# Routed FFN with dense row tiles: queue order of the row loads, sorting between the shared tiles, a zero fill in three short parts, one of three weight loads issued by ScalarE

## The chip, the core and the metric

The program runs on one core of one Trainium2 chip. The metric is the device time of one execution in microseconds. Everything is float32.

## What is computed

A decoder of six stages adds to `x` (4 sequences of 512 tokens, 512 channels): a gated linear attention layer with its own FFN, a context mixing, a low-rank FFN, a delta-rule attention, a cross attention and, last, a mixture of experts. The change lies in the last stage and in one helper that earlier stages call. The last stage in the reference, cut:

```python
x = x + _L1_ffn_ref(_layernorm(x), gate_w, w1, w2, w3, sw1, sw2, sw3, expert_bias)

xf = x.reshape(T, dim)                       # T = 2048, dim = 512
scores = softmax(xf @ gate_w)                # E = 8 experts
_, sel = top_k(scores + expert_bias, 2)
top_scores = take_along_axis(scores, sel)
order = argsort(sel.reshape(-1), stable=True)
token_idx = order // 2
routed_in = xf[token_idx] * top_scores.reshape(-1)[order][:, None]
h = silu(ragged_dot(routed_in, w1, counts)) * ragged_dot(routed_in, w3, counts)   # 448 hidden
routed_out = ragged_dot(h, w2, counts)
out = silu(xf @ sw1) * (xf @ sw3) @ sw2      # shared expert, all tokens
out = out.at[token_idx].add(routed_out)
```

## The kernel before

`expert_ffn` (L1936) is one block in which each engine runs its own program; semaphores join them.

**Sorting.** For each of four batches of 512 tokens VectorE normalises (`ln_stats`, `ln_norm`), TensorE transposes (`ln_turn`, L1911) and multiplies by the gate (L2126), ScalarE copies the transposes (`ln_evac`, L1920) and takes the exponentials (L2157), and VectorE picks two experts per token (`choose`, L2179). TensorE then counts the tokens ahead in the same expert (`rank`), VectorE makes the row numbers and the scaled rows (`send`, L2234), and GpSimd scatters the rows into the DRAM tensor `rows_in` with 32 indirect DMAs (L2351). `rows_in` has room for all tokens in each expert, 80 tiles of 256 rows, and is filled with zeros beforehand by `clear_rows` (L1923), ten DMAs of 4 MB that SyncE issues near the start of the program, in a block of its own. After all four batches `tiles_of` finds which expert each of 23 row tiles belongs to (`teu`) and where it lies (`rtu`).

**Tiles.** The work is 31 tiles of 256 rows: 3 tiles of the shared expert (`FIRST = 3`), 23 routed tiles, and 5 more shared ones. A tile is an `up` (L2097: w1 and w3, joined by a SiLU on ScalarE, L2175, and a product on VectorE, L2332) and a `down` (L2111: w2). A routed tile also needs its rows (`e_xr`) turned by eight transposes (`turn`, L2080). TensorE's order is

```python
for n, (s, i) in enumerate(TILES):
    if n + 1 < len(TILES) and (nx := TILES[n + 1][1]) is not None:
        turn(pe, nx)
    up(pe, n)
    if n >= 1:
        down(pe, n - 1)
```

Weights and rows have two slots each. SyncE's queue loads a routed tile `i` as w1, w3, rows, w2, after it has seen that the `up` of tile `i - 2` is done and that its `turn` is; it then stores the results of tile `i - 2` (L2049):

```python
sp.wait_ge(Se["ex_h"], 2 * FM * (n - 1))
sp.wait_ge(Se["ex_tr"], 2 * (i - 1))
ex = sp.value_load(teu[0:1, i:i + 1], ...)            # L2033
sp.dma_start(w1[slot]...)                             # L2034
sp.dma_start(w3[slot]...)                             # L2036
rt = sp.value_load(rtu[0:1, i:i + 1], ...)            # L2041
sp.dma_start(xr[:, slot, :, :], row_tile(C.rows_in, rt))   # L2042
```

**End.** The results lie in `rows_out`. GpSimd gathers them with 32 indirect DMAs into 16 buffers (L2362), VectorE adds them to `x` (L2323) after the last tile, and SyncE stores `x`.

Of the kernel before, what the change touches and what calls it, by code (L numbers as in the profile page):

```python
# [15 lines left out]
ALU = mybir.AluOpType  # L16
ACT = mybir.ActivationFunctionType
AX_X = mybir.AxisListType.X
F32 = mybir.dt.float32
# [159 lines left out]

def gla_layer(nc, C, W):  # L180
# [10 lines left out]
    with ExitStack() as ctx:  # L191
# [20 lines left out]
        with ctx2:  # L212
# [51 lines left out]
            clear_rows(nc, C)  # L264
# [5 lines left out]
            with nc.Fori(0, B) as b:  # L270
# [244 lines left out]
                with nc.Block() as blk:  # L515
# [40 lines left out]
                    def _(pe):  # L556
# [6 lines left out]
                        for j in range(TJ):  # L563
# [13 lines left out]
                         (w2[:, :, :], rows(W["L0_attn_W2"]))], "g_ld")  # L577
        with nc.Fori(0, B) as b:
# [154 lines left out]
def low_rank_ffn(nc, C, W):  # L733
# [3 lines left out]
    with ExitStack() as ctx:  # L737
        def sb(name, shape, dt=F32):
# [30 lines left out]
                         (iota[:, :], everywhere(W["c_iota"]))], "f_ld")  # L769
        with nc.Block() as blk:  # L770
# [776 lines left out]

def cross_attention(nc, C, W):
# [323 lines left out]
LN_ALL = ["ln_var", "ln_rstd", "ln_xn", "ln_tr", "ln_ev"]  # L1872


def ln_stats(dve, C, S, b):

    for j in range(TJ * b, TJ * b + TJ):
        dve.bn_stats(C.st[:, j % TJ, :], C.x[:, j, :])
    dve.drain()
    for j in range(TJ * b, TJ * b + TJ):  # L1880
        dve.bn_aggr(C.mva[:, j, :], C.st[:, j % TJ, :])
    dve.drain().then_inc(S["ln_var"], 1)


def ln_rstd(act, C, S, b):

    cs = slice(TJ * b, TJ * b + TJ)
    act.wait_ge(S["ln_var"], b + 1)
    act.activation(C.rstda[:, cs], C.mva[:, cs, 1], ACT.Ln, bias=C.eps5[:, 0:1])
    act.drain()  # L1890
    act.activation(C.rstda[:, cs], C.rstda[:, cs], ACT.Exp, scale=-0.5)
    act.drain().then_inc(S["ln_rstd"], 1)


def ln_norm(dve, C, S, b, xn):

    dve.wait_ge(S["ln_rstd"], b + 1)
    for j in range(TJ * b, TJ * b + TJ):
        dve.tensor_scalar(xn(j), C.x[:, j, :], C.mva[:, j, 0:1], C.rstda[:, j:j + 1],
                          ALU.subtract, ALU.mult).then_inc(S["ln_xn"], 1)  # L1900


def ln_turn(pe, C, S, b, xn):

    for k in range(KD):
        if b >= 2:
            pe.wait_ge(S["ln_ev"], KD * (b - 2) + k + 1)
        if k == 0:
            pe.wait_ge(S["ln_xn"], TJ * b + TJ)
        for j in range(TJ):  # L1910
            mm = pe.transpose(C.ps[:, 4 * (b % 2) + k, P * j:P * j + P], xn(TJ * b + j)[:, P * k:P * k + P],  # L1911
                              C.ident[:, :])
        mm.then_inc(S["ln_tr"], 1)


def ln_evac(act, C, S, b, xT):

    for k in range(KD):
        act.wait_ge(S["ln_tr"], KD * b + k + 1)
        act.copy(xT[:, k, L * b:L * b + L], C.ps[:, 4 * (b % 2) + k, :]).then_inc(S["ln_ev"], 1)  # L1920


def clear_rows(nc, C):  # L1923


    with nc.Block() as blk:
        @blk.sync
        def _(sp):
            into = C.rows_in.rearrange("(c p n) d -> c p (n d)", p=P, n=16)
            for c in range(C.n_row_tiles // 8):  # L1930
                sp.dma_start(into[c].rearrange("p (n d) -> p n d", d=D // 2),
                             C.zero[:, :].unsqueeze(1).broadcast_to((P, 32, D // 2))
                             ).then_inc(C.cleared, 16)


def expert_ffn(nc, C, W):  # L1936
# [8 lines left out]
    FIRST = 3  # L1945
    TILES = [(s, None) for s in range(FIRST)] + [(None, i) for i in range(NR)] + [(s, None) for s in range(FIRST, NS)]
    TURN = 2 * FIRST - 1
    x, ps, ident = C.x, C.ps, C.ident
    with ExitStack() as ctx:
        def sb(name, shape, dt=F32):  # L1950
            return ctx.enter_context(nc.sbuf_tensor("e_" + name, shape, dt))

        S = Signals(nc, ctx, LN_ALL + ["e_ld", "e_sw", "e_sc", "e_scc", "e_max", "e_exp", "e_sel", "e_rank", "e_pos",
                                       "e_row", "e_cnt", "e_cntc", "e_te", "e_gat", "e_sct0", "e_sct1", "e_sct2", "e_sct3"])
# [9 lines left out]
        eoff = sb("eoff", [P, E])  # L1964
# [15 lines left out]
        gatu = sb("gatu", [P, 2, NT], U32)  # L1980
# [7 lines left out]
        tbm = sb("tbm", [P, NR])  # L1988
        teu = sb("teu", [P, NR], U32)
        rtu = sb("rtu", [P, NR], U32)  # L1990
# [8 lines left out]
        hT = sb("hT", [FP, 2, FM, TS])  # L1999

# [3 lines left out]
        def place(n):  # L2004

            s, i = TILES[n]
            return FIRST + i if i is not None else n

        def row_tile(t, value):
            return t.rearrange("(t j p) d -> p t j d", p=P, j=2)[:, bass.ds(value, 1)].rearrange("p t j d -> p (t j) d")  # L2010
# [3 lines left out]
        with nc.Block() as blk:  # L2014
            @blk.sync
            def _(sp):
# [8 lines left out]
                for i in range(NR):  # L2025
                    n = FIRST + i
                    slot = i % 2
                    if i == 0:
                        sp.wait_ge(S["e_te"], 1)
                    if i >= 2:  # L2030
                        sp.wait_ge(Se["ex_h"], 2 * FM * (n - 1))
                        sp.wait_ge(Se["ex_tr"], 2 * (i - 1))
                    ex = sp.value_load(teu[0:1, i:i + 1], min_val=0, max_val=E - 1)  # L2033
                    sp.dma_start(w1[slot][:, :, :], W["L1_ffn_w1"][bass.ds(ex, 1)].rearrange("a (k p) n -> p (a k) n", p=P)  # L2034
                                 ).then_inc(Se[f"ex_w13_{slot}"], 16)
                    sp.dma_start(w3[slot][:, :, :], W["L1_ffn_w3"][bass.ds(ex, 1)].rearrange("a (k p) n -> p (a k) n", p=P)  # L2036
                                 ).then_inc(Se[f"ex_w13_{slot}"], 16)
                    if i == 0:
                        for r in range(4):
                            sp.wait_ge(S[f"e_sct{r}"], 16 * 2 * TJ)  # L2040
# [431 lines left out]
```

## Time and profile before

| | |
|---|---|
| median of 3 runs | 7551.54 us (7551.35 to 7556.9) |
| profiled execution, its own time | 7563.8 us |
| its span in the trace | 7562.0 us |
| mean granted TensorE clock over the span | 0.873 of full speed |
| TensorE busy with matmuls | 5835.5 us, 77% |
| VectorE, ScalarE, GpSimd busy | 3222.1, 2437.6, 1800.5 us |

The times below come from the one profiled execution and count from the start of its span. A matmul that the program writes once shows as two in the trace (an `up` is 32 in the program and 64 in the trace). "Idle before" is the time for which an engine had nothing running, with the work that ended it behind the arrow. PEclk is the clock granted to TensorE, 1.00 for 2.4 GHz.

### The profile page before, as it was taken

Reading aid. Unit: us, or ns where it says so; the run is one execution under the profiler, and the core shown is the slowest. Engines: PE = TensorE matmul, PEld = TensorE weight load, DVE = VectorE, ACT = ScalarE, POOL = GpSimd, SP = SyncE. Lnnn points to the kernel's source line nnn. Section 1 sums busy time; section 2 is a strip of 40 time slices with the busy share of each in tenths; the row PEclk is TensorE's granted clock in tenths of the full one; section 3 lists DMA queues with packets and bytes.
Section 4 is the critical chain, followed back from the end, with each engine's and each line's share of the span. In section 5 each row is a group of like instructions: output and inputs, shape, how many; then the busy total and the mean of one; then the engine's idle time right before and its main releaser. Section 6 shows DMA issues by size and latency. Waiting matters only on the chain. (4 is left out here: it accounts for less than half of the span.)

```text
span 7562.0 us, 97958 instructions
## 1 busy us (share of the span) xinstructions
PE 5835.5 (77%) x35290; PEld 3949.0 (52%) x35290; DVE 3222.1 (43%) x6176; ACT 2437.6 (32%) x5843; POOL 1800.5 (24%) x2548
## 2 busy tenths in 40 slices
PE   0887769876768888888888888888688778666668
PEld 0554434333436666666666666666465456544445
DVE  0444431112335555555555555555556556300002
ACT  0444421111134444444444444444333334100000
POOL 0221210000014444444444444444000000100001
PEclk9888889987879888889989888988889899788889
DMA  8000010000000000000000000000100000233332
GB/s 270 1 0 0 0 46 0 0 7 20 4 15 13 13 13 13 13 13 13 13 7 12 13 13 13 13 13 13 34 4 1 4 4 1 97 102 102 105 104 81
DMA packets 177436, 227.76 MB, mean 30 GB/s; under 512 B 34128, under 2 KB 132432, under 8 KB 174928
## 3 DMA queue, kind: packets, MB, share of 16 engines
q1 hardware_dynamic: 155472, 195.50, 7.9%
q0 software_dynamic: 5120, 16.78, 0.7%
q10 hardware_dynamic: 16400, 9.44, 0.5%
q8 instruction: 293, 4.80, 0.3%
q14 instruction: 151, 1.24, 0.1%
HBM read 154.98 MB, written 66.72 MB: 29 GB/s over the span
## 5 line engine op out<-in xcount | busy, mean ns | idle before, releaser
L1035 PE MATMUL ps<-d_xT,d_wqkv 128*128 128x512 f32 x1536 | 722.3, 624 | 0.0
L1418 POOL TENSOR_TENSOR d_KQ<-d_KQ,d_dec 128x256 f32<-128x256 f32 x896 | 603.2, 694 | 182.3 <-PE ps L1259 112.9
L1170 DVE SCALAR_TENSOR_TENSOR d_conv<-d_raw,d_cw,d_conv 128x512 f32<-128x512 f32 x576 | 591.1, 1026 | 57.8 <-issue 24.7
L1195 POOL TENSOR_TENSOR d_M<-d_M,d_dec 128x512 f32<-128x512 f32 x64 | 100.9, 1606 | 2113.2 <-ACT d_dec L1128 2113.2
L1259 PE MATMUL ps<-d_KQ,d_kS 128*64 128x64 f32 (+1 forms) x5120 | 429.4, 265 | 174.3 <-POOLq L1421 113.8
L1259 PEld LDWEIGHTS ps<-d_KQ,d_kS 128*64 128x64 f32 (+1 forms) x5120 | 398.4, 177 | 204.9 <-POOLq L1421 134.2
L1035 PEld LDWEIGHTS ps<-d_xT,d_wqkv 128*128 128x128 f32 x1536 | 305.1, 201 | 380.4 <-issue 376.6
L1332 DVE TENSOR_TENSOR d_M<-ps,d_maskf 128x256 f32<-128x256 f32 x448 | 189.3, 423 | 513.7 <-PE ps L1259 499.1
L1861 ACT ACTIVATE a_pr<-ps,a_nm 128x496 f32<-128x496 f32 (+1 forms) x512 | 237.8, 469 | 362.7 <-DVEq L1820 359.4
L2097 PE MATMUL ps<-e_xs,e_w 128*112 128x256 f32 x1472 | 354.2, 405 | 0.0
L2332 DVE TENSOR_TENSOR e_hT<-e_sl,ps 112x256 f32<-112x256 f32 x124 | 52.1, 421 | 707.4 <-PE ps L2097 707.2
L2097 PEld LDWEIGHTS ps<-e_xs,e_w 128*112 128x112 f32 x1472 | 282.3, 193 | 67.5 <-issue 0.5
L1385 ACT ACTIVATE d_Y<-ps,d_rowm 128x256 f32<-128x256 f32 x256 | 121.7, 479 | 604.8 <-PE ps L1279 604.8
L1419 POOL TENSOR_TENSOR d_kS<-d_kS,d_dec 128x256 f32<-128x256 f32 x448 | 311.6, 696 | 0.0
L596 PE MATMUL ps<-g_xT,g_w 128*128 128x512 f32 x704 | 305.4, 596 | 4.2 <-PEq L113 4.2
L1743 PE MATMUL ps<-a_kT,a_qT 128*128 128x512 f32 x512 | 291.1, 654 | 7.5 <-PEq L54 7.5
L1846 POOL TENSOR_TENSOR a_o<-a_o 128x512 f32<-128x512 f32 x16 | 20.2, 1262 | 1076.3 <-DVE a_o L1807 1076.3
L2362 POOL DMA_INDIRECT e_xn<-rows_out,e_gatu x32 | 32.9, 1029 | 970.1 <-DMA rows_out<-e_rows 892.9
L138 PE MATMUL ps<-ident,g_xr 128*128 128x128 f32 x128 | 27.9, 409 | 303.1 <-DVE g_xr L130 303.1
L355 PE MATMUL ps<-ga_qb,ga_kS 128*128 128x256 f32 x896 | 230.1, 414 | 36.1 <-ACTq L425 34.9
L2080 PE MATMUL ps<-ident,e_xr 128*128 128x128 f32 x184 | 43.4, 414 | 271.4 <-DMA e_xr<-rows_in 271.4
L1167 DVE TENSOR_SCALAR d_conv<-d_raw,d_cw 128x512 f32<-128x512 f32 x192 | 136.9, 713 | 258.2 <-ACT d_raw L1101 234.3
(433 smaller groups left out, 12333.4 us busy)
## 6 DMA issues: line engine op xcount, KB each, us to landing
e_w<-in_L_ffn_w SPq DMA_DIRECT2D x69, 896.0 KB, 7.6
rows_in<-zero SPq DMA_DIRECT2D x10, 4096.0 KB, 29.3
d_M<-scratch SPq DMA_DIRECT2D x16, 1024.0 KB, 4.9
e_xr<-rows_in SPq DMA_DIRECT2D x23, 512.0 KB, 8.4
rows_out<-e_rows SPq DMA_DIRECT2D x23, 512.0 KB, 6.4
g_w<-in_L_attn_W SPq DMA_DIRECT2D x2, 2816.0 KB, 19.8
d_wqkv<-in_L_attn_Wq SPq DMA_DIRECT2D x17, 256.0 KB, 3.2
d_wqkv<-in_L_attn_Wk SPq DMA_DIRECT2D x17, 256.0 KB, 3.8
```

What stands on the lines that cost most here:

```text
L355: mm = pe.matmul(ps[:, pair_bank(u, l, c // 2), a:a + 256], kS[:, u, P * c:P * c + P], qb[:, u, c, :, :].rearrange("p i t -> p (i t)"), st ...
L596: mm = pe.matmul(ps[:, 2 * (m % 2) + n, :], w[:, k, P * m:P * m + P], xT[:, k, :], start=(k == 0), stop=(k == KD - 1))
L1035: mm = pe.matmul(ps[:, u % 3, :], wqkv[:, n, k, :], xT[:, k, L * b:L * b + L], start=(k == 0), stop=(k == KD - 1))
L1167: dve.tensor_scalar(out, raw[:, u % 3, 3:3 + L], cw[:, n, bass.ds(h, 1), 3], None, ALU.mult)
L1170: dve.scalar_tensor_tensor(out, raw[:, u % 3, t:t + L], cw[:, n, bass.ds(h, 1), t], out, ALU.mult, ALU.add)
L1259: mm = pe.matmul(bank[r, :, r.start // 2:r.stop // 2], kS[:, cc + r.start:cc + r.stop], t2, start=True, stop=True)
L1332: dve.tensor_tensor(second(M_[:, cs, :], w), packed(bank[:, :, 0, :], w), packed(maskf[:, l, :].unsqueeze(1).broadcast_to((P, TJ, 64)), w) ...
L1418: pool.tensor_tensor(kq2[:, q], kq2[:, q], D1.broadcast_to((P, nblk, w)), ALU.mult)
L1419: pool.tensor_tensor(kf, kf, D2.broadcast_to((P, nblk, w)), ALU.mult)
L1743: pe.matmul(ps[:, i % 3, :], qT[:, h % 4, h // 4, P * j:P * j + P], kT[:, h // 4, :], start=True, stop=True).then_inc(Sh["h_s"], 1)
L1861: act.activation(pr[:, i % 3, a:z], ps[:, i % 3, a:z], ACT.Exp, bias=nm[:, 1, h, s:s + 1], scale=float(HD) ** -0.5, accum_out=sm[:, j % 2, ...
L2097: mm = pe.matmul(ps[0:FP, 2 * (c % 2) + q, 0:TS], wt[:, k, FP * m:FP * m + FP], rhs, start=(k == 0), stop=(k == KD - 1))
```

## The change

- `rows_in` shrinks from 80 tiles of 256 rows to the 23 that are in use, each expert's rows starting at its first tile. A token's row number is therefore known only after the counts of all batches, so all 32 scatters come after `tiles_of`, and `posu` serves the gathers too (`gatu`, `rtu` and `eoff` go).
- `clear_rows` is split into three DMAs (4.2, 4.2 and 3.7 MB), each in a block of its own: one where the ten were, one after the weight load of the first layer's FFN, one after the weight load of the low-rank FFN.
- The sorting is woven between the first shared tiles; `FIRST` is 5. In the diff, `gate_weights` and the loop with `silus` are ScalarE's, `scored` and `gathered` VectorE's (`scored` comes after each product of tiles 2 and 3). The rows are scaled and scattered during tiles 2 and 3. The transposes, gates, ranks and counts take turns in two PSUM banks.
- Of a routed tile, SyncE issues the rows first, then w1, then w2 of the tile before; ScalarE looks up the expert itself and issues w3, after the SiLUs of tile `i - 2`.
- TensorE's order in a tile is `up(n)`, `turn` of the next, `down(n - 1)`.
- VectorE adds the gathered rows of the first 12 token tiles before the last `down`'s result.

```diff
+def clear_rows(nc, C, part):
+    with nc.Block() as blk:
+        @blk.sync
+        def _(sp):
+            n = 2048 if part < 2 else 23 * 256 - 4096
+            into = C.rows_in[2048 * part:2048 * part + n].rearrange("(p n) (h e) -> p (n h) e", p=P, h=2)
+            sp.dma_start(into, C.zero[:, :].unsqueeze(1).broadcast_to((P, n // 64, D // 2))).then_inc(C.cleared, 16)
...
-            for c in range(C.n_row_tiles // 8):
-                sp.dma_start(into[c].rearrange("p (n d) -> p n d", d=D // 2),
-                             C.zero[:, :].unsqueeze(1).broadcast_to((P, 32, D // 2))
-                             ).then_inc(C.cleared, 16)
...
-    FIRST = 3
+    FIRST = 5
...
+                for i in range(2, NR):
+                    ex.append(sp.value_load(teu[0:1, i:i + 1], min_val=0, max_val=E - 1))
+                    sp.wait_ge(Se["ex_h"], 2 * FM * (FIRST + i - 1))
+                    sp.wait_ge(Se["ex_tr"], 2 * (i - 1))
+                    rows_of(i)
+                    up_weights(i, ex[i])
+                    if i >= 3:
+                        sp.wait_ge(Se["ex_y"], 2 * (FIRST + i - 2))
+                    down_weights(i - 1, ex[i - 1])
+                    if i >= 3:
+                        results_of(i - 3)
...
+                for b in (0, 1):
+                    normed(b)
+                    gate(b)
+                up(0)
+                for b in (2, 3):
+                    normed(b)
+                    gate(b)
+                rank(0)
+                rank(1)
+                up(1)
+                down(0)
+                rank(2)
+                rank(3)
+                count()
+                for n in range(2, LAST + 1):
+                    up(n)
+                    if n < LAST and TILES[n + 1][1] is not None:
+                        turn(TILES[n + 1][1])
+                    down(n - 1)
+                down(LAST)
...
+                def gate_weights(i):
+                    slot = i % 2
+                    if i == 0:
+                        act.wait_ge(S["e_te"], 1)
+                    ex = act.value_load(teu[0:1, i:i + 1], min_val=0, max_val=E - 1)
+                    if i >= 2:
+                        act.wait_ge(Se["ex_h"], 2 * FM * (FIRST + i - 1))
+                    act.dma_start(w3[slot][:, :, :], W["L1_ffn_w3"][bass.ds(ex, 1)].rearrange("a (k p) n -> p (a k) n", p=P)
+                                  ).then_inc(Se[f"ex_w13_{slot}"], 16)
...
+                for n in range(2, LAST + 1):
+                    silus(n)
+                    if n == 2:
+                        gate_weights(0)
+                        gate_weights(1)
+                    if TILES[n][1] is not None and TILES[n][1] + 2 < NR:
+                        gate_weights(TILES[n][1] + 2)
+                    if n < LAST and TILES[n + 1][1] is not None:
+                        turned(TILES[n + 1][1])
...
+                def scored(q):
+                    for j, r in PAIRS[4 * q:4 * q + 4]:
+                        if r == 0:
+                            if j >= 4:
+                                dve.wait_ge(S[f"e_sct{j % 4}"], 16 * (j // 4))
+                            op = dve.tensor_scalar(rows_[:, j % 4, :], xn[:, j, :], s2[:, j, 0:1], None, ALU.mult)
+                        else:
+                            if j % 2 == 0:
+                                dve.drain()
+                            op = dve.tensor_scalar(xn[:, j, :], xn[:, j, :], s2[:, j, 1:2], None, ALU.mult)
+                        op.then_inc(S["e_row"], 1)
...
+                    added(n - 1)
+                    if n == LAST:
+                        dve.drain()
+                        for t in range(NT - 4):
+                            gathered(t)
+                added(LAST)
...
-                    pool.wait_ge(S["e_pos"], b + 1)
+                pool.wait_ge(S["e_te"], 1)
```

How the instructions stand on SyncE's queue, in the middle of the routed tiles: one tile before the change (`e_w_0` and `e_w_1` are the weight slots, the first two loads of a tile being w1 and w3, the 112x4x512 one w2).

```order
L2033 TENSOR_LOAD e_teu
L2033 ISA x2
L2034 ISA
L2034 DMA e_w_1<-in_L_ffn_w 128x4x448
L2036 DMA e_w_1<-in_L_ffn_w 128x4x448
L2041 TENSOR_LOAD e_rtu
L2041 ISA x2
L2042 ISA
L2042 DMA e_xr<-rows_in 128x2x512
L2045 DMA e_w_1<-in_L_ffn_w 112x4x512
L2049 DMA rows_out<-e_rows 128x2x512
```

The same place after the change, one tile:

```order
L2038 TENSOR_LOAD e_teu
L2038 ISA x2
L2019 DMA e_xr<-rows_in 128x2x512
L2010 ISA
L2010 DMA e_w_1<-in_L_ffn_w 128x4x448
L2015 DMA e_w_0<-in_L_ffn_w 112x4x512
L2024 DMA rows_out<-e_rows 128x2x512
```

An `ISA` row is register work. The rows moved from third to first, w3 left the queue, the second look-up went, and w2 is now that of the tile before (the other slot).

TensorE, from the start of the stage to the first routed tile. Before:

```order
L1911 MATMUL ps<-ident,e_xn 128x128 x16
L2065 MATMUL ps<-e_sel,e_tri 128x32
L2067 MATMUL ps<-e_csx,ones 128x32
L2126 MATMUL ps<-e_gw,e_xT 128x8 x16
L2065 MATMUL ps<-e_sel,e_tri 128x32
L2067 MATMUL ps<-e_csx,ones 128x32
L2131 MATMUL ps<-e_csx,ones 128x8
L2097 MATMUL ps<-e_xT,e_w_2 112x256 x64
L2111 MATMUL ps<-e_w_2,e_hT 128x512 x8
L2080 MATMUL ps<-ident,e_xr 128x128 x8
```

After (the rows from the second gate on):

```order
L2086 MATMUL ps<-e_gw,e_xT 128x8 x16
L2134 MATMUL ps<-e_xT,e_w_2 112x256 x32
L2075 MATMUL ps<-ident,e_xn 128x128 x16
L2086 MATMUL ps<-e_gw,e_xT 128x8 x16
L2075 MATMUL ps<-ident,e_xn 128x128 x16
L2086 MATMUL ps<-e_gw,e_xT 128x8 x16
L2094 MATMUL ps<-e_sel,e_tri 128x32
L2096 MATMUL ps<-e_csx,ones 128x32
L2094 MATMUL ps<-e_sel,e_tri 128x32
L2096 MATMUL ps<-e_csx,ones 128x32
L2134 MATMUL ps<-e_xT,e_w_2 112x256 x32
L2148 MATMUL ps<-e_w_2,e_hT 128x512 x8
```

Where all `up`s stood behind the last count (L2131), one now stands between the gates of batches 1 and 2, and one behind the second rank; transposes of rows (L2115, not in the piece) come behind `up(4)` instead of ahead of `up(2)`.

ScalarE, one routed tile after the change (before, its rows were the two copies and the four SiLUs alone):

```order
L2214 ACTIVATE e_sl<-ps 112x256 x4
L2195 TENSOR_LOAD e_teu
L2195 ISA x2
L2198 ISA
L2198 DMA e_w_0<-in_L_ffn_w 128x4x448
L2206 COPY e_xs<-ps 128x512 x2
```

The look-up and the issue of w3 stand between the SiLUs of a tile and the copies of the next tile's transposes.

## Rows read from the trace of the kernel before

**Rows 1.** The page's first line.
```profile
span 7562.0 us, 97958 instructions
```
**Rows 2.** The page's costliest groups: busy, mean ns | idle before, releaser.
```profile
L2080 PE MATMUL ps<-ident,e_xr 128*128 128x128 f32 x184 | 43.4, 414 | 271.4 <-DMA e_xr<-rows_in 271.4
```
**Rows 3.** Timeline of SyncE's queue near the start: start us, us, what.
```profile
46.57 105.78 SPq L1931 DMA_DIRECT2D rows_in<-zero  x10
```
**Rows 4.** Line 1931 by itself: duration ns min/median/max, first and last start.
```profile
L1931 SPq DMA_DIRECT2D rows_in<-zero x10: 654/12022/12468, 46.6 to 140.3; - x10
```
**Rows 5.** Timeline behind the zero fill: VectorE's first instruction.
```profile
153.05 0.17 DVE L268 TENSOR_SCALAR ga_bkgn<-ga_bkg 128x4 f32<-128x4 f32 x1 [130.64 <-PEq L1926]
```
**Rows 6.** Timeline of the sorting, from the last stage's first instruction.
```profile
6437.05 0.07 DVE L2283 MEMSET e_csx<- 128x8 f32 x1 [1.05 <-PEq L54]
...
6444.04 3.65 PE L1911 MATMUL ps<-ident,e_xn 128*128 128x128 f32 x16 [8.95 <-DVE e_xn L1899]
...
6447.15 1.28 ACT L1891 ACT_TABLE_LOAD   x1
...
6448.74 2.05 ACT L1920 COPY e_xT<-ps 128x512 f32<-128x512 f32 x4
...
6450.94 6.69 PE L2126 MATMUL ps<-e_gw,e_xT 128*128 128x8 f32 x32 [3.26 <-ACT e_xT L1920]
...
6463.79 1.91 DVE L1899 TENSOR_SCALAR e_xn<-x,mva,rstda 128x512 f32<-128x512 f32 x4
...
6531.77 0.17 DVE L2240 COPY e_cnt<-ps 128x8 f32<-128x8 f32 x1 [1.23 <-PE ps L2131]
...
6538.20 11.42 PE L2097 MATMUL ps<-e_xT,e_w 128*112 128x256 f32 x40 [6.48 <-issue]
```
**Rows 7.** The chain that ended last, one routed tile: start us, us, what.
```profile
6953.64 8.79 DMA e_xr<-rows_in
6962.47 1.97 PE ps L2080 x8
6964.44 14.97 PE ps L2097 x64
6979.41 6.88 PE ps L2111 x16
...
7000.06 1.97 PE ps L2080 x8
```
**Rows 8.** The same chain, a tile whose rows lay ready.
```profile
6577.69 13.81 PE ps L2097 x64
6591.50 6.87 PE ps L2111 x16
6598.37 0.88 PE ps L2080 x8
```
**Rows 9.** Timeline of SyncE's queue, the first weight load of that tile.
```profile
6950.68 0.37 SPq L2034 DMA_DIRECT2D e_w<-in_L_ffn_w  x1
```
**Rows 10.** Line 2042 by itself: from issue to landing.
```profile
DMA to landing us min/median/max: 3.5/8.4/9.6
```
**Rows 11.** Windows: us, busy (count) PE, PEld, DVE, ACT, POOL, PEclk, DMA share, GB/s.
```profile
6990.00:7391.00 401.00, 257.24 (x949) 182.62 (x950) 31.91 (x63) 29.73 (x66) 0.00 (x0) 0.81 0.31 103
7391.00:7530.00 139.00, 138.77 (x517) 92.69 (x515) 21.04 (x41) 9.20 (x24) 15.17 (x16) 1.00 0.16 49
6948.77:6962.47 13.70, 0.00 (x0) 0.00 (x1) 0.69 (x1) 0.00 (x0) 0.00 (x0) 0.65 0.85 277
```
**Rows 12.** Timeline of GpSimd during the scatters of the third batch.
```profile
6521.24 0.96 POOL L2351 DMA_INDIRECT rows_in<-e_rows,e_posu  x1 [0.30 <-issue]
```
**Rows 13.** Line 2351 by itself: from issue to landing.
```profile
DMA to landing us min/median/max: 2.7/2.7/6.3
```
**Rows 14.** The chain that ended last, TensorE's last work.
```profile
7516.04 13.75 PE ps L2111 x32
```
**Rows 15.** Timeline of VectorE behind it.
```profile
7530.59 13.76 DVE L2323 TENSOR_TENSOR x<-x,e_xn 128x512 f32<-128x512 f32 x20
```

More of the change, by code:

```diff
@@ L2062, in _, with ready, normed @@
             def _(pe):
[L2063 to L2065 removed]
+                def ready(item):
+                    n = MISC.index(item)
+                    if n >= 2:
+                        sem, count = evicted(MISC[n - 2])
+                        pe.wait_ge(S[sem], count)
+                    return ps[:, BANK[item], :]
+                def normed(b):
+                    for k in range(KD):
+                        bank = ready(("T", b, k))
+                        if k == 0:
+                            pe.wait_ge(S["ln_xn"], TJ * b + TJ)
+                        for j in range(TJ):
+                            mm = pe.transpose(bank[:, P * j:P * j + P], xn_of(TJ * b + j)[:, P * k:P * k + P], ident[:, :])
+                        mm.then_inc(S["m_made"], 1)
@@ new lines, in gate @@
+                def gate(b):
+                    bank = ready(("G", b))
+                    pe.wait_ge(S["m_act"], evicted(("T", b, KD - 1))[1])
+                    if b == 0:
+                        pe.wait_ge(S["e_ld"], 4 * 16)
+                    for j in range(TJ):
+                        for k in range(KD):
+                            t = TJ * b + j
+                            mm = pe.matmul(bank[:, E * j:E * j + E], xT[:, k, P * t:P * t + P], gw[:, k, :],
+                                           start=(k == 0), stop=(k == KD - 1))
+                    mm.then_inc(S["m_made"], 1)
@@ L2129, in _ @@
-                pe.wait_ge(S["e_sel"], B)
-                rank(pe, B - 1)
-                pe.matmul(ps[:, 2, 0:E], C.ones[:, :], csx[:, NT, :], start=True, stop=True).then_inc(S["e_cnt"], 1)
-                pe.wait_ge(S["e_cntc"], 1)
-                pe.wait_ge(S["e_pos"], B)
-                pe.wait_ge(S["e_sw"], 3 * 16)
-                for n, (s, i) in enumerate(TILES):
-                    if n + 1 < len(TILES) and (nx := TILES[n + 1][1]) is not None:
-                        turn(pe, nx)
-                    up(pe, n)
-                    if n >= 1:
-                        down(pe, n - 1)
@@ L2166, in turned, with silus @@
                                  ).then_inc(Se["ex_xt"], 1)
-                for n in range(len(TILES)):
-                    if n + 1 < len(TILES) and (nx := TILES[n + 1][1]) is not None:
-                        turned(nx)
+                def silus(n):
                     for c in range(FM * n, FM * n + FM):
```

381 lines of the change are left out of this document (178 added, 203 removed).

## The prediction

> **What bounds the kernel now.** I read the page first: TensorE is busy for 77% of a span of 7562.0 us [rows 1], so the question is where the other 23% lies and who holds it. Of the page's costliest groups one speaks of a wait and not of work: the transposes of the routed rows take 43.4 us, and TensorE stood idle for 271.4 us ahead of them, all of it until a row load had landed [rows 2]. That sent me to three places.
>
> The routed tiles, in the chain that ended last: a tile goes from transpose to transpose in 7000.06 − 6962.47 = 37.59 us, of which the load of the rows is 8.79 us and the matmuls 1.97 + 14.97 + 6.88 = 23.82 [rows 7]. TensorE is thus idle for 13.77 us per tile. In that idle time SyncE first issues w1 [rows 9], then w3 and a second look-up, and the rows only 3 us later, so they land behind both weights. A tile whose rows lay ready costs 13.81 + 6.87 + 0.88 = 21.56 us for the same instructions [rows 8]: after idle time the clock stands at its lower level for a while (0.81 over the routed tiles, 1.00 where TensorE never stops [rows 11]).
>
> The sorting: from the stage's first instruction at 6437.05 to the first `up` at 6538.20 are 101.15 us in which no tile is worked on [rows 6].
>
> The start: ten zero fills keep SyncE from 46.57 to 152.35 [rows 3]. One alone takes 0.654 us to issue, most take 12 us [rows 4], because the queue takes no more than the transfers ahead of it let go. The block's end holds everyone: VectorE's next instruction starts at 153.05 [rows 5].
>
> **The zero fill.** One fill issued into an empty queue: 0.65 us plus the 0.70 us from the last issue to VectorE's start [rows 3 to 5]. From 46.57 to 153.05 are 106.48; with one fill 1.35: saves 105.1. The two new blocks cost the same 1.35 each if the queue is empty there, 2.7. Their transfers (the first's ten move 42 MB in 106 us, so 4.2 MB some 11 us, an estimate) lie under stages that load nothing in that time. Net **102.4 us**. Bounds: 12 us more for each if an issue waited as the median did [rows 4], so 78 to 105.
>
> **The sorting.** I follow the new order from the stage's first instruction at 0, with today's durations [rows 6]. Transposes start at 7.0 today; the statistics of batch 1 now come ahead of the normalisation, I take 8. Transposes 3.65, the last copy 0.6 and the gate 6.69 make 11: the first gate ends at 19. ScalarE then takes the reciprocal root of batch 2 (two table loads of 1.28 and two short activations, 3.2) before it copies batch 1, whose last two transposes wait for that (3.4): gate at 25.8, ends at 32.5. `up(0)` follows. It starts cold, 14.97 [rows 7]: 47.5. `choose(0)` (6.2 from the gate's end, 6457.63, to the normalisation at 6463.79) lies beside it. Then the last product and normalisation of batch 2, 2.4; transposes, copy, gate, 11; the root and normalisation of batch 3, 5.2; again 11: 77.1. `choose(1)` 6.2 and the rank 1.3 (an estimate from the 1.23 us wait at 6531.77): 84.6. `up(1)`, cold, 14.97, with `choose(2)` beside it, and `down(0)` 6.87: 106.5. The addition 0.8, `choose(3)` 6.2, rank and count 2 (an estimate): 115.5. So `up(2)` starts at about **116**, 15 us later than today's first `up`, but two `up`s and a `down` are done. Every edge is a hand-over that I priced from similar ones, so 106 to 136.
>
> **The tiles.** Left from there: one cold `up` 14.97, 28 warm ones of 13.81, 30 `down`s of 6.87, 23 transposes of 0.88: 14.97 + 386.7 + 206.1 + 20.2 = 628.0. TensorE ends at 744. Today it ends at 7516.04 + 13.75 − 6437.05 = 1092.7 [rows 6, 14]. Gain **348.7 us**.
>
> That needs every load to hide. After the change the rows of tile `i` are issued when `up(i − 2)` ends and needed 0.88 + 6.87 + 13.81 = 21.6 us later; w1 and w3 are needed 8 us after that. Today the slowest row load behind two weights lands in 9.6 us [rows 10]. The traffic of a whole tile (3 x 0.92 + 2 x 0.52 = 3.8 MB) went through in the 13.70 us from 6948.77 on, at a DMA share of 0.85 [rows 11], well under 21.56. SyncE's later waits in an iteration (the `down` and the copy of tile `i − 3`) fall about 8 us after the `up`, so the next rows are not held back. ScalarE's look-up and its issue of w3 I cost at nothing: they are hidden by the 6.87 us of the `down` that separates the transposes from the `up` that needs their copies. SyncE needed 2.96 us from w1 at 6950.68 to the rows at 6953.64, an issue and a look-up [rows 7, 9]; were the cover gone, that would be 23 x 3 = 69 us.
>
> The first routed tile is tight. Today 6.4 us lie between the count's copy and the first `up`, for about the arithmetic that now makes `teu` and the row numbers [rows 6]; I take 6, so 122. The first scaled row follows at 123; 32 scatters at 0.96 + 0.30 [rows 12] take 40.3; landing 2.7 to 6.3 [rows 13]; a row load alone 3.5 [rows 10]: 170 to 174. TensorE comes to that transpose at 116 + 14.97 + 6.87 + 13.81 + 6.87 + 13.81 = 172.3. I charge **2 us**, 0 to 8. VectorE's waits for free row buffers are behind GpSimd's pace there, and each chunk's product goes ahead of the rows, so `up(2)` and `up(3)` should keep their pace.
>
> **The end.** VectorE starts to add gathered rows at 7530.59 today [rows 15], 0.8 us after TensorE's end, and from there 31.4 us are left: GpSimd's second 16 gathers, their landing, the last store. Now these start after the last but one `down`'s result, 6.87 us earlier: **7 us** (0 if the last additions wait for TensorE after all, 8).
>
> **The sum.** 102.4 + 348.7 + 7 − 2 = 456.1. The profiled execution took 7563.8 us, 1.8 more than its span: 7107.7. The median of the runs shown is 12.3 us lower than that execution, so I subtract 12.3: **7095.4, say 7096**. A measurement of this kernel tells 0.2% (15 us) from no change.
>
> **A rule that speaks against it.** The scatters now fall beside VectorE's products and scalings. Today the scalings of the rows already lie beside scatters, which keep their 1.26 us [rows 12], so I charge nothing. The Trainium skill, "SBUF — State Buffer", "Who interferes with whom", says that some VectorE copies and scalings take a port pair that GpSimd also needs, and that GpSimd then blocks for the whole instruction and writes its DMA descriptors late. The trace of before, with its 1.26 us, does not show it.
>
> **Rivals.**
> - *The routed tiles still wait, for another load.* For: 3.8 MB must pass in 21.56 us instead of 37.59, and two queues now share the engines, so a row load can sit behind weights after all. Against: rows 10 and 11. With half of the wait left a tile costs 23.82 + 6.9 = 30.7, 23 x 9.1 = 210 more: 7306. Chance 0.08.
> - *The scatters are held up by VectorE.* For: VectorE has far more to do beside them than today. Against: rows 12. GpSimd blocked for all of VectorE's work in tiles 2 and 3, 32 scalings at a quarter of the 1.91 us that four normalisations of the same shape take [rows 6] and 12 products and additions at most at a twentieth of 13.76 us each [rows 15], 15.3 + 8.3 = 23.6: the first routed rows come that much later and TensorE waits, 7120. Chance 0.10.
> - *A later zero fill stalls its stage*, because another load is still in the queue, 12 us each: 7120. Chance 0.05.
> - *Slower than before.* TensorE then runs without a pause for 628 us; at before it never did so for more than the 139 us of rows 11, where the clock stayed at 1.00. Were the clock taken back under that load to its lower level, 628 us would become up to 1256: 7724. From a mean clock of 628 / (628 + 456) = 0.58 on the change would lose. Nothing in the trace shows a clock that falls while TensorE is busy. Chance 0.02.
>
> **Chances.** The forecast, every load hidden and the sorting within its bounds, has 0.75 and gives 7075 to 7120 (sorting −10 to +20, the first routed tile up to +6). The second and third rival end within 7140. The range 7070 to 7165 leaves out the first and the last rival, 0.10, and something I have not seen. Faster by over 0.2%: 0.97; within: 0.01; slower: 0.02.
>
> **What the new profile would show.** The zero fill as three issues under 1 us, and the attention's first normalisation at about 48 us. Routed tiles at 21.56 us from `up` to `up` at a clock of 1.00, with no idle time ahead of the transposes; if a row load ends idle time there, the first rival holds. `up(2)` about 116 us after the stage's first instruction, a scatter every 1.26 us (more: the second rival), and an idle time ahead of the first routed transposes of 0 to 8 us. TensorE's end about 25 us ahead of the span's. I would be wrong most easily where I followed the sorting, and where a load is needed from a queue whose order I took for granted.

## The result, and the profile after

| | before | after |
|---|---|---|
| median of 4 runs each | 7551.44 us (7545.17 to 7556.9) | 7091.25 us (7084.47 to 7102.89) |
| ratio, 95% interval | | 0.9392 [0.9376, 0.9409] |
| profiled execution, span | 7562.0 us | 7101.1 us |

The forecast was 7096 us in 7070 to 7165. The span became 460.9 us shorter, where the sum of the prediction had 456.1.

The start, in the timeline of all engines (start us, us, what):

```profile
46.71 0.60 SPq L188 DMA_DIRECT2D rows_in<-zero  x1
48.02 0.17 DVE L279 TENSOR_SCALAR ga_bkgn<-ga_bkg 128x4 f32<-128x4 f32 x1 [25.37 <-PEq L183]
```

One fill is issued in 0.60 us, and VectorE goes on at 48.02 instead of 153.05 [rows 5].

The sorting, in the timelines of VectorE and TensorE from the stage's first instruction:

```profile
6338.27 0.07 DVE L2368 MEMSET e_csx<- 128x8 f32 x1 [1.11 <-DVEq L54]
...
6369.15 16.01 PE L2134 MATMUL ps<-e_xT,e_w 128*112 128x256 f32 x64
...
6416.71 16.12 PE L2134 MATMUL ps<-e_xT,e_w 128*112 128x256 f32 x64
```

L2134 is an `up`: `up(0)` and `up(1)` lie inside the sorting. The rest is read from the chain that ended last (start us, us, what): `up(2)`, the first routed transposes, one routed tile, and the end.

```profile
6447.71 15.91 PE ps L2134 x64
...
6491.17 13.81 PE ps L2134 x64
6504.98 0.87 PE ps L2115 x8
6505.85 6.87 PE ps L2148 x16
6512.72 13.82 PE ps L2134 x64
6526.54 0.87 PE ps L2115 x8
...
7062.86 6.88 PE ps L2148 x16
...
7072.27 1.15 POOL e_xn L2426
...
7092.87 4.96 DMA e_xn<-rows_out,e_posu
...
7097.92 0.69 DVE x L2361
```

`up(2)` starts 6447.71 − 6338.27 = 109.4 us after the stage's first instruction. A routed tile goes from transpose to transpose in 21.56 us (37.59 in [rows 7]), with no wait in it. The last `down` of TensorE (6.87 us, off this chain) follows the one at 7062.86, so TensorE ends at 7076.6; the second 16 gathers (7072.27 to 7092.87) and their additions set the end.

The groups of instructions (busy us, mean ns | idle before), the loads of line 2019 by themselves, and a window over the routed tiles (us, busy of PE, PEld, DVE, ACT, POOL, PEclk, DMA share, GB/s):

```profile
L2115 PE MATMUL ps<-ident,e_xr 128*128 128x128 f32 x184 | 23.8, 273 | 0.0
```
```profile
L2019 SPq DMA_DIRECT2D e_xr<-rows_in x23: 363/371/464, 6499.1 to 6957.7; - x23
...
DMA to landing us min/median/max: 3.6/3.9/5.1
```
```profile
6504.98:7076.60 571.62, 571.62 (x2297) 398.23 (x2294) 87.24 (x168) 64.53 (x150) 18.61 (x20) 1.00 0.48 153
```

The 271.4 us of [rows 2] are 0.0, and TensorE is busy for all of 571.62 us at a granted clock of 1.00.

### The profile page after: what moved, and what is told of

It is laid out like the page before. It is cut to its first block and busy times, and to the rows that moved or that the text cites. A ratio compares the mean times of both kernels' runs of the same rounds, so it can differ in the third digit from the quotient of the medians.

```text
span 7101.1 us, 97915 instructions
## 1 busy us (share of the span) xinstructions
PE 5778.6 (81%) x35290; PEld 3905.4 (55%) x35290; DVE 3214.5 (45%) x6149; ACT 2439.9 (34%) x5846; POOL 1799.3 (25%) x2548
## 5 line engine op out<-in xcount | busy, mean ns | idle before, releaser
L2134 PE MATMUL ps<-e_xs,e_w 128*112 128x256 f32 x1472 | 321.5, 379 | 0.0
L2134 PEld LDWEIGHTS ps<-e_xs,e_w 128*112 128x112 f32 x1472 | 260.5, 177 | 66.8 <-issue 11.3
L608 PEld LDWEIGHTS ps<-g_xT,g_w 128*128 128x128 f32 x704 | 136.1, 194 | 176.2 <-issue 176.2
L1490 PE MATMUL ps<-d_wo,d_kS 128*128 128x512 f32 x512 | 224.0, 595 | 10.3 <-DVE d_kS L1499 10.3
L1348 DVE COPY_PREDICATED d_A<-d_masku,ps 128x256 f32<-128x256 uint32 x448 | 231.4, 517 | 0.0
L2214 ACT ACTIVATE e_sl<-ps 112x256 f32<-112x256 f32 x124 | 47.5, 383 | 525.4 <-PE ps L2134 525.4
```

The lines of the kernel that those rows point to most:

```text
L608: mm = pe.matmul(ps[:, 2 * (m % 2) + n, :], w[:, k, P * m:P * m + P], xT[:, k, :], start=(k == 0), stop=(k == KD - 1))
L1348: dve.copy_predicated(second(A_[:, cs, :], w), packed(masku[:, l, :].unsqueeze(1).broadcast_to((P, TJ, 64)), w), packed(bank[:, :, 1, :], ...
L1490: pe.matmul(ps[:, n % 8, :], kS[:, P * n:P * n + P], wo[:, :], start=True, stop=True).then_inc(Sr["r_y"], 1)
L2134: mm = pe.matmul(ps[0:FP, 2 * (c % 2) + q, 0:TS], wt[:, k, FP * m:FP * m + FP], rhs, start=(k == 0), stop=(k == KD - 1))
```

## The experiments

Two spans recur, both read from a kernel's own trace: *sorting*, from the stage's first instruction to the first `up` behind the last count, and *tiles*, from `up(2)` to TensorE's end (109.4 and 7076.60 − 6447.71 = 628.9 in the changed kernel). They are needed because the code ahead of the last stage, the same in eight of the executions here, let it start anywhere from 6317.5 to 6341.6 us. Ratios are to the kernel before on the same chip. "Theory A" and "rival" are the names that the expectations, written before each run, give to the two outcomes.

### What made the routed tiles wait

Three things changed there: TensorE's order, the order in the queue, and (with the code's new order) that SyncE issues a tile's loads before it waits for older results. The first two were tried alone on the kernel before.

The turn late (`b_turn_late`):

```diff
-                    if n + 1 < len(TILES) and (nx := TILES[n + 1][1]) is not None:
-                        turn(pe, nx)
                     up(pe, n)
+                    if n + 1 < len(TILES) and (nx := TILES[n + 1][1]) is not None:
+                        turn(pe, nx)
...
```

ScalarE's copies of the turned rows move behind its SiLUs with it.

> The kernel before with one thing changed: TensorE's order in a tile is up(n), turn of the next, down(n - 1), and ScalarE's copies of the turned rows stand behind the SiLUs to match; the queue stays w1, w3, rows, w2 on SyncE. Theory A (what cost the 13.77 us per routed tile was the place of the turn, which asked for the rows some 14 us too early): the rows now land 11 to 13 us after SyncE has seen the up of tile i - 2 and the results of tile i - 3 (about 20 us after that up) and are needed 21.6 us after it, so the idle time goes to 0 to 2 us per tile, ups take 13.81 us, and the time falls by 23 x (37.59 - 21.56) = 369 us, at the least 320: 7180 to 7230. Theory B (the queue's order is what counts, the rows behind two weights): the idle time stays at 6 us or more per tile, and less than 200 us are gained: above 7350.

7231.47 us, ratio 0.9579 [0.9563, 0.9595]. The rows first (`b_rows_first`):

```diff
+                    if i >= 1:
+                        rt = sp.value_load(rtu[0:1, i:i + 1], ...)
+                        sp.dma_start(xr[:, slot, :, :], row_tile(C.rows_in, rt))...
                     sp.dma_start(w1[slot][:, :, :], ...
...
```

> The kernel before with one thing changed: SyncE looks up the row tile and issues the rows ahead of w1 and w3 (from the second routed tile on); TensorE's order stays turn, up, down. Theory A (the place of the turn decides): the rows are still issued only after the results of tile i - 3 have been copied, some 8 us after the up of tile i - 2, and are wanted at about that moment; only the 3 us of the issue and look-up ahead of them and some 4 us of their landing go. Idle time per tile 13.77 -> about 6.3 us with ups still at 14.97: 23 x 7.4 = 170 us, 7350 to 7420. Theory B (the order in the queue decides): the idle time all but goes, tiles of 22 to 24 us, 310 to 360 us gained: 7190 to 7240.

7445.22 us, ratio 0.9859 [0.9843, 0.9875]. The transposes' groups of the two:

```profile
L2080 PE MATMUL ps<-ident,e_xr 128*128 128x128 f32 x184 | 24.5, 276 | 4.5 <-DMA e_xr<-rows_in 4.5
```
```profile
L2083 PE MATMUL ps<-ident,e_xr 128*128 128x128 f32 x184 | 42.5, 407 | 172.4 <-DMA e_xr<-rows_in 172.4
```

The late turn alone takes 271.4 us of idle time to 4.5, the rows first to 172.4. My 369 us for the first was too much: I multiplied by 23 tiles, and of the 23 only 21 waited before, one of them for just 2.8 us; 20 x 16.03 would have been 321, and 7550.37 − 7231.47 = 318.9 were measured. The rows first brought less than theory A had: 8.6 us per waiting tile are left, not 6.3, and the time is above its 7350 to 7420. What held the rows-first kernel is in its chain, between two tiles:

```profile
6862.40 6.88 PE ps L2114 x16
...
6869.31 0.70 DVE e_rows L2318
...
6870.03 0.37 SPq L2052
...
6871.08 1.08 SPq L2035
...
6872.59 5.41 DMA e_xr<-rows_in
...
6878.04 1.97 PE ps L2083 x8
```

A `down` ends, VectorE copies its result, SyncE stores it (L2052), and only then looks up the next tile and issues its rows. The loop is closed: the transposes stand right behind the `down`, and the loads stand behind that `down`'s store.

The same three from the other side: the changed kernel with the old queue (`a_old_queue`), with the old turn (`a_turn_early`), and with both (`a_early_old_queue`):

```diff
-                    rows_of(i)
                     up_weights(i, ex[i])
+                    gate_weights(i, ex[i])
+                    rows_of(i)
...
```
```diff
-                    up(n)
                     if n < LAST and TILES[n + 1][1] is not None:
                         turn(TILES[n + 1][1])
+                    up(n)
```

In the first, SyncE issues w3 again (`gate_weights`) and ScalarE nothing; in the second, ScalarE's copies stay behind the SiLUs.

> The changed kernel with its queue undone: SyncE issues w1, w3 and then the rows of a routed tile, as before, and ScalarE issues nothing; TensorE's order and the place of the results' wait stay as changed. Theory A (the turn's place gives every load room, so the queue's order is worth nothing): rows land at most some 12 us after the up of tile i - 2 and are wanted 21.6 us after it: no idle time ahead of the turns, 7080 to 7105, the changed kernel's time. Theory B (rows first and a second queue are needed): idle time ahead of the turns again, 7120 or more.

> The changed kernel with TensorE's order undone: turn of the next tile, up, down, while the rows stay first in SyncE's queue and the issue of rows no longer waits for the results of a tile. The rows are then wanted when the down behind the up of tile i - 2 ends, 6.87 us after that up. They are issued within 1 us of it and landed in 3.9 us at the median (5.1 at most) in the changed kernel: about 5 of 6.87 us. Theory A (rows issued at once are early enough even for an early turn): no idle time, 7080 to 7110. Theory B (the late turn is needed): 1 to 5 us of idle time per tile and ups at up to 15.9 us: 7130 to 7250.

> The changed kernel with both undone: the turn ahead of the up, and SyncE issuing w1, w3, rows; only the place of the results' wait stays as changed. Theory A (it takes one of the two, either is enough): the rows are issued some 2 us after the up of tile i - 2 and land 8 to 9 us later behind two weights, wanted after 6.87: 3 to 5 us of idle time per tile, ups 1 to 2 us longer at the lower clock, 20 to 23 tiles: 7170 to 7260. Theory B (it was the results' wait ahead of the next tile's loads that cost the time, not the order on either engine): no idle time, 7080 to 7110.

7091.38 us, 0.9392 [0.9373, 0.9410]; 7108.46, 0.9410 [0.9394, 0.9426]; 7162.91, 0.9485 [0.9469, 0.9501]. TensorE's waits for rows in the last two (in total, times, longest us; in the first there is none), and a tile of the last in its chain:

```profile
PE ps L2115 <- DMA e_xr<-rows_in: 11.7, 1, 11.7
```
```profile
PE ps L2123 <- DMA e_xr<-rows_in: 58.0, 22, 12.8
```
```profile
6814.46 0.38 SPq L2010
...
6815.45 8.02 DMA e_xr<-rows_in
...
6823.51 1.10 PE ps L2123 x8
6824.61 13.83 PE ps L2142 x64
```

Without the first tile, whose wait of 11.7 and 12.8 us is one for the scatters (there the early turn is wanted a whole `up` earlier, which I had not counted), the old turn waits for nothing, and both together wait (58.0 − 12.8) / 21 = 2.15 us per tile, less than the 3 to 5 that theory A gave them, so that the time, too, is below its 7170 to 7260. So:

| turn | loads behind the older result's store | rows in the queue | idle ahead of the turns, us |
|---|---|---|---|
| early | yes | third (before) | 271.4 |
| early | yes | first | 172.4 |
| late | yes | third | 4.5 |
| early | no | third | 45.2 + 12.8 |
| early | no | first | 0 + 11.7 |
| late | no | third | 0 |
| late | no | first (after) | 0 |

The late turn or the freed loads each end most of it. With the late turn the queue's order and ScalarE's share of it are worth nothing: the *tiles* took 629.0 us with the old queue (6433.71 to 7062.72), 628.9 with the new. The Trainium skill, "DMA: Bandwidth & Descriptors", "Issuing engines are not separate DMA queues", says that issuing from several engines saves only the sequencer's time; this agrees.

### The sorting

The sorting ahead of the first tiles instead of between them (`a_unwoven`):

```diff
-                for b in (0, 1):
+                for b in range(B):
                     normed(b)
                     gate(b)
+                for b in range(B):
+                    rank(b)
+                count()
                 up(0)
...
                 up(1)
                 down(0)
```

> The changed kernel, but all sorting ahead of the first tiles: all four gates, all ranks, the count, then up(0), up(1), down(0), on TensorE, ScalarE and VectorE. up(0), up(1) and down(0) took 15.88 + 15.93 + 6.88 = 38.7 us in the changed kernel. Theory A (the two ups fill idle time of the sorting): without them the sorting takes about what it took before, 94.7 us from the stage's first instruction to the count's copy, and up(2) starts at 94.7 + 38.7 = 133 us or a little earlier instead of 109.4: 15 to 25 us slower. Rival (the sorting waits for the ups as much as it hides them): 0 to 10 us slower.

7089.72 us, 0.9390 [0.9372, 0.9408]: the changed kernel's time. VectorE's first instruction of the stage, and TensorE's timeline from the last count:

```profile
6336.79 0.07 DVE L2363 MEMSET e_csx<- 128x8 f32 x1 [1.11 <-DVEq L54]
```
```profile
6408.33 0.57 PE L2102 MATMUL ps<-e_csx,ones 128*128 128x8 f32 x2
6408.76 29.67 PE L2134 MATMUL ps<-e_xT,e_w 128*112 128x256 f32 x128
...
6445.13 13.98 PE L2134 MATMUL ps<-e_xT,e_w 128*112 128x256 f32 x64
```

The count thus ended after 72.1 us (94.7 before, [rows 6]), and `up(2)` started after 108.3 (109.3 in the same view of the changed kernel, and up to 116.0 in other executions with its sorting). The `up`s between the batches hide nothing, although TensorE stood idle for 27 of the 72.1 us: in the woven order VectorE's normalisation of batch 2 stands behind the products of `up(0)`, so the sorting waits for the `up` that fills its gap. And the sorting itself had become 22.6 us shorter than before. Another 6.4 us went behind the count: before, the first `up` also waited for the row numbers of the last batch (`pe.wait_ge(S["e_pos"], B)`), which VectorE makes after `tiles_of`, and so started at 101.15 [rows 6]; in the changed kernel no `up` waits for them. My own first explanation was the scaling of the rows on VectorE, which had moved out of it. `b_no_sends` is the kernel before without the scaling and the scatters, so that the routed rows stay zeros:

```diff
-                    for j in range(TJ):
-                        for r in range(2):
-                            ...
-                            dve.tensor_scalar(rows_[:, q % 4, :], xn[:, TJ * b + j, :], s2[...], None, ALU.mult)...
...
```

> The kernel before without the scaling and scattering of the routed rows: the row numbers are still worked out and the row tiles loaded, but they hold zeros, so the routed experts add nothing. Before, the first up started 101.15 us after the stage's first instruction; with the sorting unwoven in the changed kernel, where scalings and scatters come after the sorting, the count ended after 72.0 us. Theory A (the scalings between the batches, which wait for free row buffers, held VectorE and with it the sorting): the first up starts after 72 to 80 us, and the kernel is 21 to 29 us faster. Rival (other things of the new sorting count: the next batch's statistics ahead of the normalisation, PSUM banks, the order on ScalarE): 95 us or more, at most 6 us faster.

7546.31 us, 0.9991 [0.9981, 1.0001]: the rival. The count ended after 89.1 us, the first `up` started after 95.9:

```profile
6433.66 0.07 DVE L2275 MEMSET e_csx<- 128x8 f32 x1 [1.05 <-PEq L54]
```
```profile
6522.23 0.57 PE L2130 MATMUL ps<-e_csx,ones 128*128 128x8 f32 x2
6529.57 29.66 PE L2096 MATMUL ps<-e_xT,e_w 128*112 128x256 f32 x128 [6.77 <-issue]
```

The last run added the order of the changed kernel's sorting (`b_order`):

```diff
-                for b in range(B):
-                    ln_norm(dve, C, S, b, xn_of)
-                    if b + 1 < B:
-                        ln_stats(dve, C, S, b + 1)
-                    if b >= 1:
-                        send(b - 1)
-                    choose(b)
...
+                ln_norm(dve, C, S, 2, xn_of)
+                choose(0)
+                ln_norm(dve, C, S, 3, xn_of)
+                for b in range(1, B):
+                    choose(b)
...
```

> The kernel before without the scaling and scattering of the routed rows (the routed experts add nothing, as in the run that left these out), and with the order of the changed kernel's sorting without its first tiles: on VectorE the normalisation of the next two batches ahead of a batch's choice, on ScalarE a batch's copies ahead of the exponentials of the one before, on TensorE all gates ahead of all ranks; the row numbers of all four batches come behind the ranks. Without the scalings alone, the last count ended 89.1 us after the stage's first instruction, and the first up started at 95.9; in the changed kernel with the sorting ahead of the tiles the count ended at 72.1. Theory A (a batch's normalisation, which stood behind the choice of the batch before, made the four batches run one after the other): the count ends at 72 to 76 and the first up starts at 79 to 86, since the row numbers of four batches, some 1.5 us each, still lie between. Rival (it is something else of the new sorting, such as its two PSUM banks or the row numbers that moved out of it): the count ends at 86 or later.

7522.49 us, 0.9966 [0.9955, 0.9976]: 26.8 us below the kernel before on its chip, where `b_no_sends` was 3.7 below it on its own. TensorE's first two gates in both, `b_no_sends` first, and the first `up` of `b_order`:

```profile
6447.56 6.66 PE L2125 MATMUL ps<-e_gw,e_xT 128*128 128x8 f32 x32 [3.26 <-ACT e_xT L1920]
6462.34 3.67 PE L1911 MATMUL ps<-ident,e_xn 128*128 128x128 f32 x16 [8.12 <-DVE e_xn L1899]
...
6469.33 6.96 PE L2125 MATMUL ps<-e_gw,e_xT 128*128 128x8 f32 x32 [2.62 <-ACT e_xT L1920]
```
```profile
6441.49 0.07 DVE L2286 MEMSET e_csx<- 128x8 f32 x1 [1.05 <-PEq L54]
```
```profile
6456.07 4.02 PE L2122 MATMUL ps<-e_gw,e_xT 128*128 128x8 f32 x32 [0.77 <-ACT e_xT L1920]
6459.94 3.29 PE L1911 MATMUL ps<-ident,e_xn 128*128 128x128 f32 x16
6465.77 6.64 PE L2122 MATMUL ps<-e_gw,e_xT 128*128 128x8 f32 x32 [2.54 <-ACT e_xT L1920]
...
6511.36 30.81 PE L2096 MATMUL ps<-e_xT,e_w 128*112 128x256 f32 x128 [4.58 <-DVE e_cnt L2243]
```

In the first kernel each batch's transposes wait 8 us for a normalisation that stands behind the choice of the batch before; the gates are 18.8 to 22.4 us apart. In the second they are 9.7 to 13.5 us apart, TensorE's last count ends after 65.3 us instead of 89.1, and the first `up` starts after 69.9: even earlier than theory A had it. That order is where the sorting's time went. `b_order` also moves the row numbers behind the ranks, but in `b_no_sends` they were not on that chain: VectorE made those of the first batch within 1.2 us from 6466.75, and then stood idle for 8.6 us until ScalarE had copied the next gate's scores. Which of the three engines' orders it takes, no run separates.

### The fills, the first routed tile, the end

All three fills at the start (`a_fills_start`):

```diff
+            for part in range(3):
                 n = 2048 if part < 2 else 23 * 256 - 4096
...
-        clear_rows(nc, C, 1)
-        clear_rows(nc, C, 2)
```

> The changed kernel, but the three zero fills stand in one block at the start. Of the ten fills of before the median took 12.0 us to issue. Theory A (an issue waits as soon as another fill is ahead of it): 0.6 + 12 + 12 = 25 us at the start instead of 0.6, so VectorE's first instruction starts at about 72 instead of 48.0, less some 3 us for the two blocks that go: 15 to 25 us slower. Rival (the queue takes three fills, and only the later of ten had to wait): 2 to 3 us at the start, the kernel at the same time to 3 us faster. Apart from that: the stage of the first layer's FFN was 6.5 us longer in the changed kernel (562.5 -> 569.0). If the fill in its stretch is the cause, it goes back to about 563 here; if it is TensorE's clock there, it stays near 569.

7106.84 us, 0.9416 [0.9400, 0.9431].

```profile
L189 SPq DMA_DIRECT2D rows_in<-zero x3: 611/8155/12017, 47.3 to 56.1; - x3
```

Three fills take 20.88 us to issue instead of 0.60, as theory A had it, and VectorE starts at 68.86. The stage of the first layer's FFN took 565.5 us here. With the fill in it, it took 569.0 to 569.2 us in seven executions here and 565.8 in one; before, and in its four variants, 562.3 to 562.5. So the fill is not the whole cause, and what else made this stage longer stays open.

One shared tile fewer ahead (`a_first4`, `FIRST = 4`):

> The changed kernel with FIRST = 4: one shared tile fewer ahead of the first routed one, one more behind the last. The work is the same. In the changed kernel the first routed rows landed 2.3 us ahead of the turn that wants them; now the turn is wanted one up and one down, 13.8 + 6.9 = 20.7 us, earlier. Theory A (the first routed tile is bound by the 32 scatters): TensorE waits 18 to 19 us there and the next up starts at the lower clock: 7105 to 7115. Rival (the scatters end earlier when the tiles around them differ, or the wait is made up later): under 8 us, not to be told from the changed kernel's 7091.

7122.41 us, 0.9427 [0.9412, 0.9443].

```profile
PE ps L2115 <- DMA e_xr<-rows_in: 18.4, 1, 18.4
```

The wait is theory A's, though the time is above its 7105 to 7115. The *tiles* took 649.4 us (6453.26 to 7102.69), 20.5 us more. The profiled executions lie 7129.15 − 7102.89 = 26.3 us apart: the rest is a stage that began 2.9 us later and a sorting of 112.0 us instead of 109.4.

32 buffers for the gathers (`a_32_buffers`), and the changed kernel again beside it:

```diff
-                        if q >= NT:
-                            pool.wait_ge(Se["ex_add"], (q - NT) // 2 + 1)
                         pool.indirect_dma_start(
-                            xn[:, q % NT, :], None, C.rows_out,
+                            landing(q), None, C.rows_out,
```

> The changed kernel with 32 buffers for the gathered rows instead of 16 (the turned tokens, the row buffers and the routed rows are free by then and serve too), so GpSimd waits for no addition, and VectorE adds the first ten token tiles' rows between the products of the last tile. In the changed kernel 24.5 us lie between TensorE's end and the span's, the second 16 gathers at 1.37 us each among them. Theory A (the gathers' wait for free buffers sets the tail): all 32 gathers, some 44 us, start when the routed results are stored, under the shared tiles behind them, and what is left is the last additions, one store and the program's end: 9 to 11 us, 14 to 16 us faster than the changed kernel, 7070 to 7080. Rival (the last result's addition and the stores set it, the gathers are hidden anyway): 0 to 5 us faster.

> The changed kernel as it is, for a time on the same chip as the two others: 7084 to 7103, a ratio of 0.939 to the kernel before.

7089.22 us, 0.9385 [0.9373, 0.9397], and 7096.88 us, 0.9402 [0.9388, 0.9415]. The end of the first in its chain:

```profile
7065.45 13.79 PE ps L2157 x32
...
7079.26 0.69 DVE x L2353
...
7083.55 0.69 DVE x L2370
```

From TensorE's end (7079.24) to the span's (7086.7) are 7.5 us instead of 24.5: theory A, and 17 us in the trace. The times show only 7.7 us, with intervals that overlap, so that this kernel beats the changed one is likely and not shown. (In its profiled execution the sorting took 116.0 us, 6.6 more than in the changed kernel's two.)

## Why the prediction was right, and where not

The span's 460.9 us split at the last stage's first instruction and at TensorE's end: 7562.0 − 7101.1 = 98.8 + 354.4 + 7.7, where the prediction had 102.4 + (348.7 − 2) + 7.

**The zero fill.** VectorE starts 105.0 us earlier, as worked out, and the two later blocks issue in under 0.6 us. Where the first layer's FFN ends, 99.2 are left (1612.98 − 1513.74): that stage took 6.5 us longer, a term that the prediction put at nothing and whose cause stays open. That 98.8 are left at the last stage tells no more, since its start moves by 24 us between executions of the same code.

**The tiles.** Predicted 628.0 from `up(2)`, measured 628.9; the difference is the first `up`, 15.91 instead of 14.97, which was near the shortest of the `up`s behind a wait before (14.92 to 15.86). The first rival falls: no load ends idle time. But the step in "what bounds the kernel now" that laid the idle time to SyncE's issues of w1 and w3 ahead of the rows was too short a look. Undoing them alone brought 99 of the 271.4 us. The chain of before, read further back, has the store of the older result behind the `down` at 6979.41 [rows 7], and the rows only after it:

```profile
6986.32 0.70 DVE e_rows L2315
...
6987.03 0.37 SPq L2049
...
6991.17 8.85 DMA e_xr<-rows_in
```

The forecast held because the change opens that loop twice, by the late turn and by loads that no longer stand behind the store.

**The sorting.** Predicted 116 with bounds of 106 to 136, measured 109.4. The size was right and its cause was not: I priced the gain as two `up`s and a `down` laid beside the sorting, and `a_unwoven` shows that this brings nothing. `b_order` shows the batches' order on the three engines as what shortened it (22.6 us), and the row numbers that no `up` waits for any more gave 6.4. I had followed the new order edge by edge without asking what the same edges give without the `up`s: the edges brought the number near, and that the wrong reason did not spoil it is luck.

**The first routed tile.** Its rows were issued at 6499.1 and landed 3.6 us later, 2.3 us ahead of the transposes at 6504.98; I had charged 2 us, and there was no wait. `a_first4` confirms that the scatters bind that point: 20.7 us earlier it waits 18.4.

**The end.** 32.2 us became 24.5: 7.7 for a predicted 7.

**The rivals.** Beside VectorE's scalings 24 of the 32 scatters took 0.96 to 0.97 us and eight 1.14 to 1.49; all 32 took 42.2 us for a predicted 40.3, so the second rival did not come. The fills issued in 0.60, 0.56 and 0.55 us (third rival). TensorE ran 571.62 us without a pause at a clock of 1.00 (fourth).

**The level.** I took off 12.3 us because the profiled execution of before lay that much above the median; that of after lay 7102.89 − 7091.25 = 11.6 above its own. The terms missed by −3.6 (fill), +6.6 (sorting), −0.9 (tiles), +2 (first routed tile) and +0.7 (end), which add up to the 4.8 us between 460.9 and 456.1.

## What to carry to other kernels

When an engine waits for a load, follow the chain back past the load's issue until it reaches the waiting engine's own last instruction: here the loop ran through a result's store, and a consumer moved back by one matmul block was worth more than a reordered queue. Work woven between the steps of a serial chain brought nothing here, though the chain had gaps, because its steps came to stand behind the woven work; run that chain, put in a good order by itself, unwoven first. Compare a stage by its own first and last instruction where its start moves by more between runs than the edit is worth.

## What the runs showed of the hardware

Idle times of 2.15 us per tile (`a_early_old_queue`) left the `up`s behind them at 13.83 us in 19 of 21 tiles (the other two took 14.41 and 15.51), at a granted clock of 0.99 over the routed tiles. With 8.2 to 9.2 us (`b_rows_first`) they took 14.25 to 15.84 at 0.87, and with 13 to 14 us (the kernel before) 14.92 to 15.70 at 0.82, waits included. A single wait of 2.8 us there was followed by an `up` of 15.86.

The same sorting took 109.4 us in two executions, 112.0 to 112.1 in four and 116.0 in two (granted clock 0.74 in the changed kernel's 109.4 us, 0.68 in the 116.0 us of `a_32_buffers`), while the *tiles* behind it agreed within 0.1 us wherever no load was late.

GpSimd issued gathers in 0.94 to 0.98 us alone, and in 1.06 to 1.78 us while VectorE added gathered rows (`a_32_buffers`, start us, us, what):

```profile
7054.74 0.94 POOL L2440 DMA_INDIRECT e_xT<-rows_out,e_posu  x1 [0.30 <-issue]
...
7058.82 1.60 POOL L2440 DMA_INDIRECT e_xT<-rows_out,e_posu  x1 [0.30 <-issue]
```
```profile
7055.64 2.83 DVE L2370 TENSOR_TENSOR x<-x,e_xn 128x512 f32<-128x512 f32 x4
```

The slower issues begin with VectorE's first addition at 7055.64; of the 15 from then on two took 0.95 us, and both began while VectorE ran no such addition. The Trainium skill, "SBUF — State Buffer", "Who interferes with whom", says that a VectorE instruction with two inputs in SBUF contends with GpSimd's reads; these additions, which have both inputs there, agree with it. Its other rule, weighed in the prediction, by which scalings can block GpSimd, does not show in most of the scatters beside scalings (24 of 32 kept their 0.96 us); whether scalings held the other eight, no run tells.
